# Value products of an attention block issued in pairs on TensorE

## The edit

The order of TensorE alone is changed: each even value product now stands directly in front of the odd one that follows it. Nothing else differs; all other steps keep their order among themselves, and each product still waits for the same semaphores.

```diff
-" max.0.0 s1.7 v s1.8 s1.9 s1.10 s2.0 s2.1 s1.11 s2.2 s1.12 s1.13 s1.14 s1.15 max.1.0 s1.16"
-" pv.0 s1.17 pv.1 s1.18 s1.19 s1.20 s2.3 max.2.0 s1.21 s2.4 s1.22 s2.5 s1.23 s1.24 max.3.0 s1.25 max.0.1 s1.26"
-" pv.2 s2.6 s1.27 s2.7 s1.28 s1.29 s2.8 pv.3 s1.30 s2.9 s2.10 s1.31 s1.32 max.1.1 s1.33 s2.11 pv.4 s2.12 s1.34"
-" s2.13 s1.35 o.0.0 s2.14 s1.36 s2.15 pv.5 s1.37 s2.16 s1.38 s2.17 pv.6 s2.18 s1.39 s2.19 s1.40 s1.41 s2.20"
-" max.2.1 s2.21 s1.42 pv.7 s2.22 s2.23 s1.43 s1.44 pv.8 s2.24 s2.25 pv.9 o.1.0 pv.10 pv.11 s2.26 s2.27 max.3.1"
-" pv.12 s2.28 pv.13 s2.29 ot.0 s2.30 pv.14 s2.31 pv.15 s2.32 y.0 s2.33 s2.34 pv.16 pv.17 s2.35 s2.36 pv.18 s2.37"
-" o.0.1 s2.38 pv.19 pv.20 s2.39 pv.21 pv.22 x2t.0 pv.23 lg.0 o.1.1 gu.0.0 gu.0.1 ot.1 gu.0.2 y.1 gu.0.3 gu.0.4"
+" s1.10 s2.0 s2.1 s1.11 s2.2 s1.12 s1.13 s1.14 s1.15 max.1.0 s1.16 s1.17 pv.0 pv.1 s1.18 s1.19 s1.20 s2.3"
+" max.2.0 s1.21 s2.4 s1.22 s2.5 s1.23 s1.24 max.3.0 s1.25 max.0.1 s1.26 s2.6 s1.27 s2.7 s1.28 s1.29 s2.8 pv.2"
+" pv.3 s1.30 s2.9 s2.10 s1.31 s1.32 max.1.1 s1.33 s2.11 s2.12 s1.34 s2.13 s1.35 o.0.0 s2.14 s1.36 s2.15 pv.4"
+" pv.5 s1.37 s2.16 s1.38 s2.17 s2.18 s1.39 s2.19 s1.40 s1.41 s2.20 max.2.1 s2.21 s1.42 pv.6 pv.7 s2.22 s2.23"
+" s1.43 s1.44 s2.24 s2.25 pv.8 pv.9 o.1.0 pv.10 pv.11 s2.26 s2.27 max.3.1 s2.28 pv.12 pv.13 s2.29 ot.0 s2.30"
+" s2.31 pv.14 pv.15 s2.32 y.0 s2.33 s2.34 pv.16 pv.17 s2.35 s2.36 s2.37 o.0.1 s2.38 pv.18 pv.19 s2.39 pv.20"
+" pv.21 x2t.0 pv.22 pv.23 lg.0 o.1.1 gu.0.0 gu.0.1 ot.1 gu.0.2 y.1 gu.0.3 gu.0.4 down.0.0 ct.0 fill_late.3"
```

## The program it belongs to

```python
# x: (8, 512, 128); 16 heads of 8 dimensions
h = layernorm(x) * (1 + ca) + sa
q, k, v = split_heads(h @ Wq + bq), split_heads(h @ Wk + bk), split_heads(h @ Wv + bv)
att = softmax(where(causal, q @ k.T / sqrt(8), -inf))
o = att @ v                                   # the value products
x = x + ga * (layernorm(o @ Wo + bo) * gamma + beta)
h = layernorm(x) * (1 + cb) + sb
x = x + gb * (top2_of_8_experts(h) + shared_expert(h))
```

## Baseline

| | |
|---|---|
| time, median of three | 97.8 us (97.7 to 98.22) |
| the profiled execution's own time | 97.17 us |
| its span on the slowest core, core 4 | 95.4 us |
| TensorE matmul busy | 81.6 us (86%) |
| VectorE / ScalarE / GpSimd busy | 62.6 / 42.4 / 32.0 us |
| the chain that ended last: value products (L890) | 10% of the span |
| the chain: `s2` scores (L867) | 10% of the span |
| value products: first and last start | 35.5 and 70.3 us |

### One profiled run, no edit

One profiled execution on the slowest core, in us unless ns is written; L12 is line 12 of the kernel. 1 busy time (PEld: TensorE's weight loads), 2 busy tenths in 40 slices (PEclk: granted clock), 3 DMA queues, 4 the chain that ended last, 5 costly groups with the idle time before them and its releaser, 6 DMA issues.

```text
span 95.4 us, 1767 instructions; the slowest of 8 cores (93.2 to 95.4 us)
## 1 busy us (share of the span) xinstructions
PE 81.6 (86%) x563; PEld 45.9 (48%) x563; DVE 62.6 (66%) x247; ACT 42.4 (44%) x92; POOL 32.0 (34%) x65
## 2 busy tenths in 40 slices
PE   5936999799804987779999999999989999999970
PEld 2306445542703522424455444473548685697850
DVE  4688228789201999999999952003808958788860
ACT  4970248101110520546988975869654531234300
POOL 6750004012682060171778987053500032000000
PEclk9999999975555599999999999999999999999999
DMA  0989917816777710000000000000000000000201
GB/s 5 224 174 297 336 42 238 202 19 136 218 197 201 191 41 3 0 3 4 1 9 3 0 6 0 9 0 3 0 7 0 0 0 0 0 0 0 60 2 55
DMA packets 3705, 6.40 MB, mean 67 GB/s; under 512 B 560, under 2 KB 2736, under 8 KB 3696
## 3 DMA queue, kind: packets, MB, share of 16 engines
q1 hardware_dynamic: 3552, 6.08, 23.8%
q10 hardware_dynamic: 144, 0.20, 0.8%
HBM read 4.93 MB, written 1.31 MB: 65 GB/s over the span
## 4 chain that ended last, share of the span: by engine, by line
PE 56%; DVE 18%; DMA 15%; SPq 3%; issue 2%; ACT 2%; DVEq 0%
PE pv_bank L890 10%; PE s_bank L867 10%; DVE s_bank L660 10%; PE s_bank L954 8%; DMA q_stack<-q_scr 8%; PE s_bank L851 6%; DMA x_in<-x 4%; PE s_bank L815 3%; PE s_bank L991 3%; DMA k_scr<-k_parts 3%; SPq L325 3%; PE pv_bank L786 2%; PE pv_bank L926 2%; DVE row_max L660 2%; PE misc L903 2%
## 5 line engine op out<-in xcount | busy, mean ns | idle before, releaser
L660 DVE CUSTOM_DVE_ANT_0 s_bank<-s_bank,causal_row 128x128 f32<-128x128 f32 (+3 forms) x64 | 29.1, 524 | 7.5 <-PE s_bank L851 7.5
L512 ACT ACTIVATE probs<-s_bank 128x512 f32<-128x512 f32 x40 | 22.1, 594 | 10.9 <-PE s_bank L867 10.5
L851 PE MATMUL s_bank<-k_stack,q_stack 125*128 125x512 bf16 (+3 forms) x52 | 13.7, 340 | 6.0 <-DMA q_stack<-q_scr 4.0
L867 PE MATMUL s_bank<-q_stack,k_stack 128*128 128x256 bf16 (+1 forms) x96 | 15.2, 265 | 0.0
L890 PE MATMUL pv_bank<-probs,v_aug 128*32 128x256 f32 (+1 forms) x192 | 12.8, 353 | 0.0
L447 POOL TENSOR_SCALAR_AFFINE_SELECT probs<-probs 128x512 f32<-128x512 f32 x15 | 9.4, 636 | 6.2 <-ACT probs L512 6.1
L867 PEld LDWEIGHTS s_bank<-q_stack,k_stack 128*128 128x128 bf16 x96 | 7.2, 100 | 7.5 <-issue 6.0
L954 PE MATMUL s_bank<-h2T,ffn_sb 128*128 128x256 f32 x40 | 10.1, 387 | 0.0
L851 PEld LDWEIGHTS s_bank<-k_stack,q_stack 125*128 125x128 bf16 x52 | 4.6, 105 | 11.2 <-DVE row_max L660 5.8
L660 DVE DVE_READ_ACCUMULATOR2_ANT row_max<- 128x1 f32 x64 | 8.9, 139 | 0.0
L954 PEld LDWEIGHTS s_bank<-h2T,ffn_sb 128*128 128x128 f32 x40 | 7.0, 190 | 1.0 <-issue 0.2
(11 more groups left out here) (126 smaller groups left out, 110.3 us busy)
## 6 DMA issues: line engine op xcount, KB each, us to landing
k_stack<-k_scr SPq DMA_DIRECT2D x4, 288.0 KB
q_stack<-q_scr SPq DMA_DIRECT2D x4, 288.0 KB
ffn_sb<-ffn SPq DMA_DIRECT2D x1, 960.0 KB, 10.6
late_sb<-late SPq DMA_DIRECT2D x1, 773.0 KB, 8.0
k_scr<-k_parts SPq DMA_DIRECT2D x2, 256.0 KB, 3.1
q_scr<-q_parts SPq DMA_DIRECT2D x3, 128.0 KB, 2.6
qkv_sb<-qkv SPq DMA_DIRECT2D x1, 320.0 KB, 5.3
x_in<-x SPq DMA_DIRECT2D x2, 128.0 KB, 3.7
```

Of the source, the lines that this page charges most:

```text
L512: nc.scalar.activation(probs[:, 512 * n:512 * (n + 1)], s2_bank[n % S2_BANKS][:, :], ACT.Exp, scale=SCALE).then_inc(exp_done, 1)
L660: inst = nc.vector.tensor_tensor_reduce(out=src, in0=src, in1=causal_row[:, T - w:T], scale=1.0, scalar=MASKED, op0=ALU.add, op1=ALU.max, ...
L851: inst = nc.tensor.matmul(dst[:, at:at + w], q, k, start=True, stop=True)
L867: inst = nc.tensor.matmul(dst[:, at:at + P * nq], k_stack[:, hh, P * kt:P * (kt + 1)], q_stack[:, hh, P * qt:P * (qt + nq)], start=not mas ...
```

## Measured

Change in run time: +1.1%.

The changed kernel takes 99.19 us (median of 11 runs, 98.25 to 100.25), the kernel before 97.92 us beside it. The ratio is 1.0112, 95% interval 1.0071 to 1.0153: slower by about 1.1%. The profiled execution of the changed kernel took 98.25 us, with a span of 96.4 us on its slowest core, core 2.

A forecast was written before the change was run, and what follows sets the result against it. The prediction took TensorE to bound 41 to 70 us, ScalarE close behind. 1.75 us gross less 1.1 us of waits left 0.6 us, a little absorbed, so 0.5 us: 97.8 - 0.5 = 97.3 us, range 96.6 to 98.2 us.

The forecast's parts named there:

- The rival: For TensorE's order: a joined block of products holds up what stands behind it, whatever ScalarE does; no chance given.
- the term for the waits: Score units crowded on two banks wait for exponentials, about 0.25 to 0.3 us at each of four; together 1.1 us.
- Two adjacent products take 1.00 us and not twice 0.57 us: TensorE's chain: joining two 256-column value products saves 0.14 us.
- 0.25 us for each of seven blocks fewer, 1.75 us: Value products on TensorE: 0.14 us from joining plus 0.11 us at the score unit behind, seven times, 1.75 us gross.
- Waits for exponentials at score units 25, 28, 31 and 37, 1.1 us in all: Unit n needs the exponential of unit n-2 to empty its bank; these four wait about 0.25 to 0.3 us each.
- Seven pairs on the path, the early ones as good as the late: Of eight fewer blocks, all but the one at 36 us, where VectorE ends the waits, count at 0.25 us each.
- The next stage absorbs a little of the gain, since the transpose x2t needs x_n: After x_n's writes end at 69.27 us; the transpose can start at most about 0.6 us earlier than 69.87 us.
- The other side named by the prediction: Waits eat all 1.75 us, joined products delay the next score unit 0.6 us: 98.4 us; slower by over 0.5%: 0.20.

## Afterwards

### Why the prediction was wrong

The prediction was 97.3 us (96.6 to 98.2 us) against 97.8 us, by 1.75 us gained from seven fewer blocks of products less 1.1 us of new waits for exponentials. The kernel became 1.1% slower, 99.19 us against 97.92 us.

**The main cause: TensorE waits for exponentials that it did not wait for before.** The even products had stood between score units and had filled the time in which ScalarE empties one of two score banks. With the new order TensorE stands idle five times for an exponential, 1.7 us together, where it had no such wait. With five score banks from unit 26 on, and the new order untouched, the loss of the order over the stretch from the fifth transpose of row maxima (max.0.1, at 42 us) to the last matmul fell from 1.73 us to 0.40 us, each against the old order with the same banks, and the ratio to the kernel before from 1.0112 to 0.9963, the value that the old order has with five banks. The pairs of products 8 to 23, which by difference cost 1.11 us with two banks, gave 0.26 us with five when products 0 to 7 stood as before. With exponentials, and their masking, over half the columns alone the loss of the order was 0.56 us. The rival, that the joined blocks themselves hold up what follows, would have left the loss in place in all three.

**The step that failed is the term for the waits.** It was put at 1.1 us for four score units, and the restart behind a wait at nothing. The chain shows 2.17 us of idle time at eight units (1.68 us at five score units for exponentials, 0.23 us at two more, and 0.26 us at one unit of the row maxima for VectorE) and 0.16 us for the restart of each, about 1.3 us. The gain was smaller too: six blocks and not seven, 1.5 us. With 0.30 us won and 0.13 us lost around the router matmul, both explained below, these rows add up to an estimated loss of 1.8 us; 1.73 us were measured.

Step by step:

- *Two adjacent products take 1.00 us and not twice 0.57 us.* Right. Products 2 to 23 add up to 10.41 us on the chain before (product 23, which is not on it, by its row of the timeline, 0.43 us) and 9.53 us after, 0.88 us for seven joins, 0.13 us each. The Trainium skill, page "TensorEngine Tiling (Array Packing)", Tiling Modes, Key Properties, says that a change of tiling mode drains TensorE. This trace agrees as far as times go, with 0.14 us less for a pair of full products of 32 output columns and 0.33 us for the score unit behind one, where it is 0.22 us elsewhere; that a drain is the cause is not shown by a run.
- *0.25 us for each of seven blocks fewer, 1.75 us.* The count was wrong. The price covers a block's two borders, but one even product, product 12, already stood directly behind a transpose of maxima, which has 24 output columns. It took 0.43 us there, as long as the second of a pair (1.00 - 0.57); in the chain of the kernel before:

```profile
58.49 0.16 PE misc L898
58.65 0.43 PE pv_bank L890 x8
59.08 0.35 PE s_bank L867 x2
```

The change put a score unit between the two, and with five banks, where it does not wait, that score unit takes 0.32 to 0.33 us. Why a product is cheaper behind that transpose is not shown. With five banks the stretch from the transpose ahead of products 10 and 11 (o.1.0) to the output projection (y.0) gained 0.24 us (5.52 to 5.28 us) with the order: one block's worth. By the prediction's count products 12 to 15, four blocks, became two there, by this one the four became three, with the transpose counted as a block of its own.

- *Waits for exponentials at score units 25, 28, 31 and 37, 1.1 us in all.* The mechanism was right, the size and the list were not. Units 28, 31 and 37 wait 0.40, 0.34 and 0.38 us, and so do units 13 and 18, at 0.17 and 0.39 us, which the prediction did not name; by the chain 24 and 25 add 0.12 and 0.11 us. A unit of the row maxima waits 0.26 us for VectorE, which the prediction did not look at. Each restart costs more besides: the exponential's end is followed by 0.14 us before TensorE starts, and the score unit takes 0.38 us there instead of 0.22 us. The Trainium skill, page "Perfetto Trace Analysis", Per-engine timelines, DVE / Act Engine Instruction, says that a semaphore's update reaches other engines after the end that the profiler reports. The 0.14 us agree with that.
- *Seven pairs on the path, the early ones as good as the late.* Wrong. Pairing products 0 to 7 alone cost 0.62 us at the last matmul. Up to the end of the last unit of the row maxima, at 55 us, the other engines have little to spare (from 45 to 50 us of the changed kernel VectorE is busy 4.96 us and ScalarE 4.39 us), so a product between two scores was done in time that TensorE would otherwise have waited, and moved to the end of a row of scores it came on the path. That this loss is made of the new waits there (0.57 us for exponentials and 0.26 us for VectorE in the run with these pairs alone) is read from the trace and not isolated by a run.
- *The next stage absorbs a little of the gain, since the transpose x2t needs x_n.* In the changed kernel x2t does not wait for x_n (written by 70.15 us, x2t starts at 70.68 us), so this limit was not met. Two other things happened around the router matmul (lg.0) that follows x2t. It had waited 0.30 us for ScalarE's h2T, and product 22, now behind x2t, fills that wait. From it to the last matmul 21.72 us became 21.85 us, as in every kernel that has the pairs of products 8 to 23: product 23 now stands directly ahead of it, so the copy of the second half's values starts later and the transpose that reads it (o.1.1) comes later.
- *The other side named by the prediction* (waits eat the whole gain and the joined products delay the next score unit, 98.4 us) happened in its first half, and was given too little weight, 0.20 for slower by over 0.5%. That joined products delay the next score unit whatever the banks is not what the runs show: with five banks the pairs of products 8 to 23 gave 0.26 us.

### What to carry to other kernels

Work that stands between two uses of a small ring of buffers is also spacing. Before putting it together to save the cost of changing over, count for each buffer whether its consumer, with its delay and the restart, is done by the time the producer comes back; if not, widen the ring first (here three idle PSUM banks) or leave the filler where it is. And count a change-over at both neighbours of a block: a third operation of the same shape next to it may have paid for it already.

### What the runs showed that was not expected

- From about 40 us on the cores repeat each other: the stretch from the fifth transpose of row maxima (max.0.1) to the router matmul (lg.0) took 28.57 to 28.59 us on all eight cores before and 30.17 to 30.18 us after, while the moment of max.0.1 varied from 40.15 to 42.31 us among the cores of the kernel before. One execution of each kernel was traced, but parts that kernels share agree across them as well: the last unit of the row maxima ends 13.41 to 13.42 us behind that transpose in all three with the early pairs and full exponentials. So a difference of 0.1 us in the trace's stretch says something where eleven timed runs leave an interval of 0.8%.
- A wait of TensorE costs more than its idle time. The idle 0.40 us, which hold the 0.14 us from the end of the exponential to the first matmul, are followed by a score unit of 0.38 us instead of 0.22 us: 0.16 us come on top of what the list of waits shows.
